# Folded first-stage weights, crossed 64x64 products and a new order of TensorE's steps in a vision tower

### What is the reference?

```python
# tokeniser: patches of 16 with stride 8, DFT, 64-wide projection
h = tok(x, W)                       # (16, 64, 128, 64) -> (16, 1024, 64)
# one gradient step of a two-layer residual net on layernorm(h), then a query of the updated net
n = layernorm(h)
keys, queries, values = n @ Wk, n @ Wq, n @ Wv
alr = sigmoid(n @ Wlr + blr) * 0.1
def lmm(Ws, bs, x):
    for i in range(2): x = x + silu(x @ Ws[i] + bs[i])
    return x
gWs, gbs = grad(lambda Ws, bs: sum(mean((lmm(Ws, bs, keys) - values) ** 2, -1) * alr))(Ws, bs)
nWs, nbs = adamw(Ws, gWs), adamw(bs, gbs)
h = h + lmm(nWs, nbs, queries)
# routed FFN: 16 experts, 2 for each token
h = h + moe(layernorm(h), gate_w, gate_b, w1, w2, w3)
```

### Which lines change?

The keys are no longer made in the first stage. Wk is multiplied into both layers' weights once (Wk W0 and Wk W1), and Wk - Wv makes the difference between keys and values, so all four products of the normalised tokens read the same operand. These four are each cut into 64x64 pieces: half 0 goes straight, half 1 goes crossed, so that its two samples change places on the partitions and the four pieces of both halves stand on different quarters of TensorE. The second layer's product is the sum of Wk W1 on the tokens and W1 on the silu. A third gradient (tokens with Z1) is summed, and Wk is put in front of it in the second stage. GpSimd's two sums are gone: one is folded, the other is on VectorE. ScalarE copies the normalised tokens to a buffer of the turn and from there to the store of all turns. VectorE's operations go half by half, and TensorE's steps have a written list, four fills before the tokens' transposes.

```diff
-        wkq = sb("wkq", [128, 7, 128])
-        WK, WV, WA, W0, W1, W1T, WQ = range(7)
+        wkq = sb("wkq", [128, 11, 128])
...
-                with pool.Fori(0, PAIRS, 1) as it:
-                    k = Counts(pool, it)
-                    for c in range(2):
-                        pool.wait_ge(s["keys"], k.n[c])
-                        pool.wait_ge(s["a0"], k.n[c])
-                        pool.wait_ge(s["Tx1"], k.old)
-                        pool.wait_ge(s["d1"], k.old)
-                        pool.tensor_tensor(x1[:, c, :], keys[:, c, :], s0[:, c, :], ALU.add).then_inc(s["x1"], 1)
-                    for c in range(2):
-                        pool.wait_ge(s["d1"], k.n[c])
-                        pool.wait_ge(s["a1"], k.n[c])
-                        pool.tensor_tensor(dd[:, c, :], dd[:, c, :], s1[:, c, :], ALU.add).then_inc(s["d"], 1)
...
+                        tail_copy("Ts0", s0T, 0, "s0T", "g1")
                     if k:
                         for c in range(2):
                             act.wait_ge(s["Tx"], k.n[c])
-                            act.copy(X[:, bass.ds(it, 1), c, :], Bk[c][1][:, :]).then_inc(s["X"], 1)
+                            act.wait_ge(s["KV"], k.old)
+                            act.wait_ge(s["kept"], k.old)
+                            act.copy(xn[:, c, :], Bk[c][1][:, :]).then_inc(s["X"], 1)
                         for c in range(2):
-                            act.wait_ge(s["K"], k.n[c])
-                            act.wait_ge(s["z0"], k.old)
-                            act.wait_ge(s["x1"], k.old)
-                            act.copy(keys[:, c, :], Bk[c][0][:, :]).then_inc(s["keys"], 1)
+                            act.wait_ge(s["A"], k.n[c])
+                            act.wait_ge(s["D"], k.old)
+                            act.activation(tha[:, c, :], Bk[c][1][:, :], ACT.Tanh, bias=hbias[:, 2:3], scale=0.5).then_inc(s["tha"], 1)
                         for c in range(2):
                             act.wait_ge(s["z0"], k.n[c])
                             act.wait_ge(s["q0"], k.old)
+                            act.activation(s0[:, c, :], Bk[c][0][:, :], ACT.Silu, bias=bias[:, 0:1]).then_inc(s["s0"], 1)
+                        for c in range(2):
                             act.wait_ge(s["Z0"], k.old)
-                            act.activation(s0[:, c, :], Bk[c][1][:, :], ACT.Silu, bias=bias[:, 0:1])
-                            act.activation(q0[:, c, :], Bk[c][1][:, :], ACT.Tanh, bias=hbias[:, 0:1], scale=0.5).then_inc(s["a0"], 1)
+                            act.activation(q0[:, c, :], Bk[c][0][:, :], ACT.Tanh, bias=hbias[:, 0:1], scale=0.5).then_inc(s["a0"], 1)
                         for c in range(2):
                             act.wait_ge(s["z1"], k.n[c])
-                            act.wait_ge(s["d"], k.old)
+                            act.wait_ge(s["q1"], k.old)
+                            act.activation(s1[:, c, :], Bk[c][1][:, :], ACT.Silu, bias=bias[:, 1:2]).then_inc(s["s1"], 1)
                             act.wait_ge(s["Z1"], k.old)
-                            act.activation(s1[:, c, :], Bk[c][0][:, :], ACT.Silu, bias=bias[:, 1:2])
-                            act.activation(q1[:, c, :], Bk[c][0][:, :], ACT.Tanh, bias=hbias[:, 1:2], scale=0.5).then_inc(s["a1"], 1)
+                            act.activation(q1[:, c, :], Bk[c][1][:, :], ACT.Tanh, bias=hbias[:, 1:2], scale=0.5).then_inc(s["a1"], 1)
                         for c in range(2):
-                            act.wait_ge(s["A"], k.n[c])
-                            act.wait_ge(s["D"], k.old)
-                            act.activation(tha[:, c, :], Bk[c][0][:, :], ACT.Tanh, bias=hbias[:, 2:3], scale=0.5).then_inc(s["tha"], 1)
+                            act.wait_ge(s["X"], k.n[c])
+                            act.copy(X[:, bass.ds(it, 1), c, :], xn[:, c, :]).then_inc(s["kept"], 1)
...
+                dve.tensor_copy(wkq[:, WKT, :], MB[:, 128:256]).then_inc(w_set, 1)
+                dve.tensor_tensor(wkq[:, WKV, :], wkq[:, WK, :], wkq[:, WV, :], ALU.subtract).then_inc(w_set, 1)
+                dve.wait_ge(t_ps, 2)
+                dve.tensor_copy(wkq[:, WK0:WK0 + 2, :], MB[:, 256:512].rearrange("p (l n) -> p l n", l=2)).then_inc(w_set, 1)
...
-                    def slopes(sl, th, ready, p, q):
-                        for c in range(2):
-                            dve.wait_ge(s[ready], n[c])
-                            dve.scalar_tensor_tensor(th[:, c, :], sl[:, c, :], -1.0, th[:, c, :], ALU.add, ALU.mult).then_inc(s[p], 1)
-                        for c in range(2):
-                            dve.wait_ge(s[p], n[c])
-                            dve.scalar_tensor_tensor(th[:, c, :], sl[:, c, :], 1.0, th[:, c, :], ALU.add, ALU.subtract).then_inc(s[q], 1)
-
-                    slopes(s0, q0, "a0", "p0", "q0")
+                    def slope(c, sl, th, ready, p, q):
+                        dve.wait_ge(s[ready], n[c])
+                        dve.scalar_tensor_tensor(th[:, c, :], sl[:, c, :], -1.0, th[:, c, :], ALU.add, ALU.mult).then_inc(s[p], 1)
+                        dve.wait_ge(s[p], n[c])
+                        dve.scalar_tensor_tensor(th[:, c, :], sl[:, c, :], 1.0, th[:, c, :], ALU.add, ALU.subtract).then_inc(s[q], 1)
+
                     for c in range(2):
-                        dve.wait_ge(s["V"], n[c])
-                        dve.wait_ge(s["x1"], n[c])
+                        slope(c, s0, q0, "a0", "p0", "q0")
+                    for c in range(2):
+                        slope(c, s1, q1, "a1", "p1", "q1")
+                        dve.wait_ge(s["KV"], n[c])
+                        dve.wait_ge(s["s0"], n[c])
                         dve.wait_ge(s["E"], old)
-                        dve.tensor_tensor(dd[:, c, :], x1[:, c, :], Bk[c][1][:, :], ALU.subtract).then_inc(s["d1"], 1)
-                    slopes(s1, q1, "a1", "p1", "q1")
-                    for c in range(2):
+                        dve.tensor_tensor(dd[:, c, :], s0[:, c, :], Bk[c][0][:, :], ALU.add).then_inc(s["d1"], 1)
+                        dve.wait_ge(s["s1"], n[c])
+                        dve.wait_ge(s["d1"], n[c])
+                        dve.tensor_tensor(dd[:, c, :], dd[:, c, :], s1[:, c, :], ALU.add).then_inc(s["d"], 1)
                         dve.wait_ge(s["tha"], n[c])
                         dve.wait_ge(s["d"], n[c])
                         dve.scalar_tensor_tensor(dd[:, c, :], tha[:, c, :], 1.0, dd[:, c, :], ALU.add, ALU.mult).then_inc(s["D"], 1)
-                    for c in range(2):
                         dve.wait_ge(s["D"], n[c])
                         dve.wait_ge(s["q1"], n[c])
                         dve.wait_ge(s["TZ1"], old)
@@ -433,7 +425,6 @@
                         dve.wait_ge(s["dx"], n[c])
                         dve.wait_ge(s["TZ0"], old)
                         dve.tensor_tensor(Z0[:, c, :], dd[:, c, :], Bk[c][1][:, :], ALU.add).then_inc(s["E"], 1)
...
+                        pe.transpose(MB[:, 0:128], wkq[:, W1, :], ident)
+                        pe.transpose(MB[:, 128:256], wkq[:, WK, :], ident).then_inc(t_ps, 1)
+                pe.wait_ge(w_set, 4)
+                pe.matmul(MB[:, 256:512], wkq[:, WKT, :], wkq[:, W0:W0 + 2, :].rearrange("p l n -> p (l n)"),
+                          start=True, stop=True).then_inc(t_ps, 1)
+                pe.wait_ge(w_set, 5)
...
-                    def k_(c):
-                        pe.wait_ge(s["X"], n[c])
-                        pe.wait_ge(s["Hs"], n[c])
-                        pe.wait_ge(s["x1T"], old)
-                        mm(c, 0, WK, xk(c)).then_inc(s["K"], 1)
+                    def crossed(bank, w, name, stop=True):
+
+                        for g in range(G):
+                            rows = slice(g * D, (g + 1) * D)
+                            for c in range(2):
+                                to = g if c == 0 else G - 1 - g
+                                last = pe.matmul(Bk[c][bank][to * D:(to + 1) * D, :], wkq[rows, w, rows],
+                                                 xn[rows, c, :], start=True, stop=stop)
+                        if name:
+                            last.then_inc(s[name], 2)
+
+                    def a_(c):
+                        if c:
+                            pe.wait_ge(s["X"], n[1])
+                            pe.sem_inc(s["go"], 1)
+                            crossed(1, WA, "A")
 
                     def z_0(c):
-                        pe.wait_ge(s["keys"], n[c])
-                        mm(c, 1, W0, keys[:, c, :]).then_inc(s["z0"], 1)
+                        if c:
+                            pe.wait_ge(s["Hs"], n[1])
+                            pe.wait_ge(s["s0T"], old)
+                            pe.sem_inc(s["go"], 1)
+                            crossed(0, WK0, "z0")
 
                     def z_1(c):
-                        pe.wait_ge(s["x1"], n[c])
-                        mm(c, 0, W1, x1[:, c, :]).then_inc(s["z1"], 1)
-
```

(138 more changed lines are left out.)

5 lines of the change are left out of this document (removed).

### Where does the old version spend its time?

How to read it: one execution, slowest core, us unless ns; L and a number is a source line. 1 busy time by engine, 2 the same in 40 slices (tenths; PEclk the granted TensorE clock), 3 DMA queues, 4 the chain that set the end, 5 groups by cost and what they waited for, 6 DMA issues and landing times. The chain is left out here.

```text
span 965.7 us, 15322 instructions
## 1 busy us (share of the span) xinstructions
PE 701.9 (73%) x4034; PEld 456.0 (47%) x4035; DVE 453.9 (47%) x1014; ACT 321.0 (33%) x563; POOL 470.1 (49%) x467
## 2 busy tenths in 40 slices
PE   3799999999997597778763076766774577777760
PEld 3224434424434365555542065655663466666650
DVE  1246745745756548898888142322322133232320
ACT  0134444444435243333332033333331233333320
POOL 2020221121122004777767537777777277777774
PEclk9999999999999799898985589999987699888985
DMA  9995965956900291222222255555452334333320
GB/s 185 195 167 99 172 117 103 187 106 115 178 0 1 49 204 42 71 71 75 71 71 71 71 141 158 151 156 158 145 148 77 102 93 107 97 103 106 94 73 5
DMA packets 118113, 104.63 MB, mean 108 GB/s; under 512 B 27470, under 2 KB 111893, under 8 KB 118088
## 3 DMA queue, kind: packets, MB, share of 16 engines
q1 hardware_dynamic: 99400, 74.10, 37.5%
q0 software_dynamic: 17888, 30.06, 9.2%
q10 hardware_dynamic: 800, 0.16, 0.1%
HBM read 70.81 MB, written 35.58 MB: 110 GB/s over the span
## 5 line engine op out<-in xcount | busy, mean ns | idle before, releaser
L691 POOL DMA_INDIRECT routed_rows<-rows x128 | 129.0, 1008 | 89.7 <-issue 81.2
L1176 POOL DMA_INDIRECT out_dram<-cx x144 | 143.6, 997 | 59.3 <-issue 41.5
L1172 POOL DMA_INDIRECT routed_rows<-cx x144 | 142.3, 988 | 61.8 <-issue 40.2
L1274 PE MATMUL ct<-cst,cx 128*128 128x128 f32 x288 | 50.6, 302 | 128.1 <-DMA cx<-routed_rows 128.0
L452 PE MATMUL tok<-xb,M 128*64 128x512 f32 x512 | 131.1, 622 | 12.6 <-DMA xb<-in_x_dram 12.6
L272 POOL TENSOR_TENSOR x<-keys,s 128x512 f32<-128x512 f32 x16 | 25.8, 1614 | 219.5 <-ACT q L332 219.5
L1222 DVE TENSOR_TENSOR chid<-cgl,ch 128x512 f32<-128x512 f32 x72 | 49.5, 687 | 132.3 <-ACT cgl L1194 132.3
L1247 PE MATMUL cyp<-w3s,chT 128*128 x576 | 96.1, 318 | 9.9 <-issue 6.0
L1274 PEld LDWEIGHTS ct<-cst,cx 128*128 128x128 f32 x288 | 32.8, 148 | 141.0 <-DMA cx<-routed_rows 140.9
L1214 DVE TENSOR_TENSOR cwy<-cyp,cx 128x256 f32<-128x256 f32 x72 | 30.5, 424 | 136.9 <-PE cyp L1247 133.2
L1247 PEld LDWEIGHTS cyp<-w3s,chT 128*128 128x128 f32 x576 | 81.5, 218 | 25.2 <-issue 24.8
(11 more groups left out here) (200 smaller groups left out, 1147.0 us busy)
## 6 DMA issues: line engine op xcount, KB each, us to landing
cx<-routed_rows SPq DMA_DIRECT2D x288, 98.5 KB
xb<-in_x_dram SPq DMA_DIRECT2D x32, 576.0 KB, 9.6
xb<-in_x_dram SPq DMA_DIRECT2D x32, 512.0 KB, 7.9
routed_rows<-pad SPq DMA_DIRECT2D x2, 1674.5 KB, 17.8
routed_rows<-cx POOLq DMA_INDIRECT x144, 2.6
out_dram<-cx POOLq DMA_INDIRECT x144, 2.2
xb<-in_x_dram SPq DMA_DIRECT2D x32, 64.0 KB, 7.6
w<-in_L_ffn_w_dram SPq DMA_DIRECT2D x4, 512.0 KB, 9.9
```

The costliest lines, as they stand in the source:

```text
L691: pool.indirect_dma_start(out=xs[0], out_offset=bass.IndirectOffsetOnAxis(ap=rows[r][:, t, SLOT:SLOT + 1].bitcast(U32), axis=0), in_=rows[ ...
L1172: pool.indirect_dma_start(out=xs[1], out_offset=bass.IndirectOffsetOnAxis(ap=xt[j][:, t, NEXT:NEXT + 1].bitcast(U32), axis=0), in_=xt[j][: ...
L1176: pool.indirect_dma_start(out=out_rows, out_offset=bass.IndirectOffsetOnAxis(ap=xt[j][:, t, ID:ID + 1].bitcast(U32), axis=0), in_=xt[j][:, ...
L1274: mm = pe.transpose(T1B[:, t * 128:(t + 1) * 128], xt[nxt.j][:, t, 0:2 * D], ident)
```

### How long did it take before?

| | |
|---|---|
| time, median of 3 | 967.79 us (965.61 to 969.36) |
| profiled execution | 967.6 us, span 965.7 us |
| mean granted clock | 0.885 |
| TensorE busy over the span | 701.9 us (73%) |
| VectorE / ScalarE / GpSimd busy | 453.9 / 321.0 / 470.1 us |
| tokeniser products (line 452) | 512 records, 131.1 us |
| GpSimd's sums for the second layer (line 272) | 16, mean 1614 ns |

### What was predicted before the run?

TensorE's own work and the few waits between its steps were taken to set the first stage's turn. 967.8 - 18 (seven overlapped turns) - 4 (last turn) + 1 (later stages) = 947 us, range 936 to 962.

### What happened to the run time?

Change in run time: -2.3%.

| | before | after |
|---|---|---|
| time, median | 967.88 us (965.61 to 969.36) | 946.26 us (944.81 to 948.03) |
| ratio | | 0.9772, 95% interval 0.9756 to 0.9788 |
| span of the profiled execution | 965.7 us | 943.8 us |
| one overlapped turn of the first stage | 35.23 us | 32.29 us |
| second stage starts (its first copy of the tokens) | 329.58 us | 311.58 us |

A forecast was written before the change was run, and what follows sets the result against it.

The forecast's parts named there:

- That a crossed group would cost as much as one tokeniser step: First stage, TensorE: four 64x64 pieces running together cost 0.86 us, as one tokeniser step of two 64-column products does.
- the feared case: First stage: pieces take turns, a crossed group costs 1.72 us, TensorE 1.3 us more a turn, about 975 us; slower 0.07.
- What the crossing is worth: First stage, TensorE: twelve full products (10.3 us) become four full ones and four crossed groups (6.9 us), 3.4 us less a turn.
- What is left of the turn's 2.94 us: First stage: the new order gives back some half microsecond more of switching and waiting a turn.
- The third gradient: First stage, TensorE: it adds two groups like the 0.63 us one, 1.3 us a turn.
- The step that failed: the last turn: First stage's last turn, without tokeniser steps: two products' and a copy's way and GpSimd's two sums leave its chain, 4 us.
- VectorE stays below its limit: First stage: VectorE, busy 16.8 of 30 us, gets one addition per half and stays below its limit.
- The seven overlapped intervals: First stage: 2.6 us less a turn, over seven overlapped turns 18 us.
- the later stages: After the first stage: they get only a wider fold, under 1 us, counted as 1 us more in the sum.
- Tokeniser steps ahead of the transposes: First stage, TensorE's list: the new order as a whole gives back some half microsecond of switching and waiting a turn.

### Why was the prediction right, and where two of its steps were not?

**The main cause.** The kernel went from 967.9 to 946.3 us mainly because a turn of the first stage, which takes two samples, went from 35.23 to 32.29 us, and that took two things at once. The crossing puts the four 64x64 products of both halves on different quarters of TensorE, so that a pair of halves costs 0.86 us where two full products cost 1.72. With straight products in an otherwise unchanged new kernel the time was 968.8 us, ratio 0.9996: nothing left. And the chain on VectorE and GpSimd had to get shorter too: the old kernel with the crossing alone took 975.8 us, slower than without. TensorE then stood 2.67 us a turn waiting for the operand of its last product, for 0.86 without the crossing, and a lower clock (0.95 to 0.99 over its turns, for 1.00) cost about 1.1 us a turn more. With both sums moved from GpSimd to VectorE and the slopes ahead of the differences it took 949.0 us, ratio 0.9777, against 0.9772 of the whole change. The moves without the crossing were not run on the old kernel; by the 0.86 us they could bring no more than about that much a turn, an estimate.

**What held.** The forecast was 947 us. That a crossed group would cost as much as one tokeniser step of two 64-column products was read from the row of the latter, and it measured the same 0.86 us; the feared case, in which the pieces take turns, did not come. What the crossing is worth, put at 3.4 us a turn, measured 3.16. The Trainium skill (TensorEngine Tiling (Array Packing), Available Configurations) lists 64x64 as four tiles, and the same page (Key Properties) says that tiles operate independently; this trace agrees, with 0.86 us for the four. Key Properties also says that a change of the tiling mode drains TensorE; here the changeover between tokeniser steps and crossed groups costs about 0.15 us (steps 1.01 us apart for 0.86 us of work), and that to full products about the same. What is left of the turn's 2.94 us beside crossing and third gradient is 0.7 us, put at about half a microsecond.

**The third gradient** was put at 1.3 us a turn, from the duration of one group of 0.63 us. It measured about 0.9 (with three quarters of it left out the turn was 0.70 us shorter), since a group's duration holds the end of its pipeline, which the next group overlaps. Price such groups by the distance of their starts.

**The step that failed: the last turn.** It was forecast 4 us shorter, because a copy, two products' way and GpSimd's sums leave its chain. It took 39.8 us for 39.4. What was forecast to leave did leave, in part: from the first product of the normalised tokens to the last product it is 15.7 us for 18.5, so 2.9 less. But that first product starts 13.1 us after the turn's first copy of the projected tokens for 9.9 before, so 3.2 later. The new list has a gradient between the two halves' transposes, and a crossed group waits for both halves. With TensorE's front of the turn put back in the order of before, crossing and all else kept, it starts after 10.6 us and the last turn takes 37.2 us. So the forecast missed what the new list costs where there are no tokeniser steps, 2.5 us.

**The step that was too bold: "VectorE stays below its limit".** By its share it does, 18.9 of 30 us. But its chain ends within 0.1 us of TensorE's last fill in the second half. With one sum put back on GpSimd the turn grew by 1.1 us and the time to 959.0 us. The forecast counted the crossing as a gain by itself and the shorter chain as little more than half a microsecond of extra; the run with the crossing alone shows that in the old kernel the first is worth less than nothing without the second. The stretch that it went by, 150 to 180 us with TensorE busy 29.9 of 30, ends just ahead of the turn's one long wait: from 181.07 to 181.93 TensorE waits for VectorE's Z.

**Terms that were missed and cancelled.** That the sum came within 1 us of the measured time is luck. The seven overlapped intervals gave 36.80 - 33.36 = 3.4 us once and 2.94 six times, 21.1 us, where 18 were forecast. The first turn starts 2.8 us later (the copy of H, the projected tokens, at 44.74 for 41.98 us), of which some is the folding of the weights: its product at 42.83 us and the copies around it stand between the tokeniser and the first transposes, 1.2 us; most of the rest, 1.35 us, is already there at the first tokeniser step, which starts at 23.84 for 22.49 us, when the input lands. And the later stages, where 1 us more was forecast, are 3.9 us shorter: 0.2 up to the first routed write and 3.7 from there to the end. In sum -21.1 + 2.8 + 0.4 (last turn) - 0.2 - 3.7 = -21.8 us, the two spans' difference within 0.1.

**Tokeniser steps ahead of the transposes** were taken for a matter of a few changeovers. With these steps spread over the front of the turn as before, the time was 955.6 us and the turn 33.86 us, because the first of them then waits about 2 us for its input, 9.1 us in six turns. The forecast saw no DMA in this. It is not the shorter turn alone: the new list frees the input's buffer later, so the load is given out 22 to 24 us after the turn's first copy of H, where the old list gives it out after 18.6. With the old list, the crossing, and sums and slopes on VectorE, the turn was 33.30 us and no step waited for a load.

### What carries over to other kernels?

Products with 64 rows and 64 columns that have different operands can share TensorE four at a time, if the second set is crossed (shown here for float32 and 512 columns); price a group as one product, and then look at what the other engines' chain does in the time that is freed, since an engine with a share of 60% can still be the one that arrives last. When a turn gets shorter or its steps move, look again at when its buffers come free and where its first loads land. An order made for full turns can cost time in the turn that has no fills. A sum that is handed to an idle engine can cost more on the chain than it takes off the busy one.

### What did the runs show of the hardware that was not expected?

**GpSimd beside VectorE.** In the kernel before, VectorE's slopes of 512 columns take 0.69 us alone and up to 1.76 us while a sum runs on GpSimd. GpSimd's sum takes 1.5 to 1.6 us in the mean there, and 1.27 us in the changed kernel with one sum put back, where VectorE waits for it. The tile's rows of before and after (duration ns least, median and most, first and last start):

```profile
L410 DVE SCALAR_TENSOR_TENSOR q<-s,q x32: 691/1119/1751, 61.5 to 313.8; 128x512 f32<-128x512 f32 x32
L413 DVE SCALAR_TENSOR_TENSOR q<-s,q x32: 676/678/1759, 63.7 to 316.1; 128x512 f32<-128x512 f32 x32
```

```profile
L401 DVE SCALAR_TENSOR_TENSOR q<-s,q x32: 682/685/693, 63.1 to 296.1; 128x512 f32<-128x512 f32 x32
L403 DVE SCALAR_TENSOR_TENSOR q<-s,q x32: 691/691/693, 63.8 to 296.9; 128x512 f32<-128x512 f32 x32
```

The Trainium skill (GPSIMD Engine Reference, Specifications) says that GpSimd shares its SBUF interfaces with VectorE, and that instructions with two inputs in SBUF contend; the slopes are such instructions, and the trace agrees.

**A loop of sums on GpSimd in the first stage goes with 3 us more in the later ones.** From the first routed write to the end, the five kernels without a sum on GpSimd took 589.1 to 590.3 us, and the three with one took 592.4 to 593.3, among them the changed kernel with one sum put back and nothing else changed (2.8 us more; one trace of each kernel). The indirect DMA's issue on GpSimd shows it, before and after:

```profile
L1172 POOL DMA_INDIRECT routed_rows<-cx x144 | 142.3, 988 | 61.8 <-issue 40.2 <-DVE cx L1216 21.6
L1176 POOL DMA_INDIRECT out_dram<-cx x144 | 143.6, 997 | 59.3 <-issue 41.5 <-DVE cx L1216 17.8
```

```profile
L1189 POOL DMA_INDIRECT routed_rows<-cx x144 | 141.1, 980 | 62.0 <-issue 39.9 <-DVE cx L1233 22.1
L1193 POOL DMA_INDIRECT out_dram<-cx x144 | 141.3, 981 | 59.5 <-issue 41.8 <-DVE cx L1233 17.7
```

About 8 and 16 ns less for each of 144 issues make 3.5 us. With the one sum put back the means are 990 and 989 ns, 10 and 8 more than without it, which make 2.6 us. Why an earlier loop goes with longer ones stays open.
